# Side-by-side norm sums with DMA row broadcast, a new instruction order in the scan, and token groups interleaved in the phases around it

**Profile.** How to read it: one execution, slowest core, us unless ns; L and a number is a source line. 1 busy time by engine, 2 the same in 40 slices (tenths; PEclk the granted TensorE clock), 3 DMA queues, 4 the chain that set the end, 5 groups by cost and what they waited for, 6 DMA issues and landing times. The chain is left out here.

```text
span 9710.1 us, 429624 instructions
## 1 busy us (share of the span) xinstructions
PE 8398.4 (86%) x167672; PEld 5251.4 (54%) x167672; DVE 5715.4 (59%) x11558; ACT 5261.4 (54%) x10949; POOL 4471.8 (46%) x6506
## 2 busy tenths in 40 slices
PE   4688888888888888889888898988888988878888
PEld 2455555555555555555555555555555555553333
DVE  2566666666666666666666666666666666662111
ACT  1555656566556656555566556565656555651121
POOL 0455555555555555555555555555555555540000
PEclk7799999999999999998999999999989998989999
DMA  0221111212112112121222112221221111220000
GB/s 26 57 47 44 48 45 49 46 48 47 47 46 49 47 47 47 47 47 46 47 49 47 46 45 48 46 48 45 47 47 47 47 47 47 47 69 4 9 10 12
DMA packets 1048686, 419.42 MB, mean 43 GB/s; under 512 B 596160, under 2 KB 1045184, under 8 KB 1047248
## 3 DMA queue, kind: packets, MB, share of 16 engines
q1 hardware_dynamic: 1046192, 392.25, 17.0%
q0 software_dynamic: 1088, 4.26, 0.1%
HBM read 290.05 MB, written 42.73 MB: 34 GB/s over the span
## 5 line engine op out<-in xcount | busy, mean ns | idle before, releaser
L1224 POOL TENSOR_TENSOR KB<-KB,tot 128x256 f32<-128x256 f32 x1553 | 1521.6, 980 | 3620.7 <-PE bank L649 3009.0
L1302 DVE SCALAR_TENSOR_TENSOR acc<-bank,hp,acc 128x510 f32<-128x510 f32 (+2 forms) x2340 | 1734.1, 741 | 57.5 <-ACT hnew L941 2.2
L1367 DVE TENSOR_TENSOR QKF<-QKF,tot 128x512 f32<-128x512 f32 x1553 | 1064.1, 685 | 1121.8 <-PE bank L675 500.0
L606 PE MATMUL bank<-hn,w_qkv 128*128 (+1 forms) x3120 | 1570.8, 626 | 5.2 <-issue 2.4
L940 ACT ACTIVATE acc<-bank,hp 128x512 f32<-128x512 f32 x780 | 532.7, 683 | 598.1 <-PE bank L606 596.7
L606 PEld LDWEIGHTS bank<-hn,w_qkv 128*128 128x128 f32 x3120 | 535.3, 191 | 430.5 <-issue 383.7
L763 PE MATMUL bank<-R,F 128*128 128x128 f32 x2064 | 418.1, 333 | 345.3 <-DMA F<-BC 337.8
L1387 DVE TENSOR_TENSOR BC<-BC,bank 128x64 f32<-128x64 f32 x1034 | 228.5, 221 | 807.5 <-PE bank L697 784.7
L952 ACT ACTIVATE Zc<-bank 128x64 f32<-128x64 f32 x1035 | 233.0, 225 | 730.1 <-PE bank L685 717.5
L697 PEld LDWEIGHTS bank<-BC,Zc 32*32 32x32 f32 x33120 | 398.9, 113 | 397.4 <-issue 351.8
L697 PE MATMUL bank<-BC,Zc 32*32 32x16 f32 x33120 | 504.0, 186 | 100.0 <-issue 97.0
(11 more groups left out here) (215 smaller groups left out, 19317.7 us busy)
## 6 DMA issues: line engine op xcount, KB each, us to landing
bb<-beta_rows SPq DMA_DIRECT2D x520, 128.0 KB, 4.0
F<-BC SPq DMA_DIRECT2D x1548, 32.0 KB
states<-StC SPq DMA_DIRECT2D x290, 128.0 KB, 1.8
w_qkv<-in_L_attn_wv_dram SPq DMA_DIRECT2D x261, 128.0 KB, 2.3
w_qkv<-in_L_attn_wq_dram SPq DMA_DIRECT2D x261, 128.0 KB, 2.2
w_qkv<-in_L_attn_wk_dram SPq DMA_DIRECT2D x261, 128.0 KB, 2.2
StA<-states SPq DMA_DIRECT2D x259, 128.0 KB, 4.5
w_o<-in_L_attn_wo_dram SPq DMA_DIRECT2D x257, 128.0 KB, 2.2
```

The costliest lines, as they stand in the source:

```text
L606: mm = eng.matmul(rows("proj_" + "qkv"[n_]), w_qkv[:, n_, k, :], hn_v[:, k, :, cols], start=(k == 0), stop=(k == KD - 1))
L1224: eng.tensor_tensor(e_, e_, t_.to_broadcast([P, C, P // (2 * m), m]), ALU.mult).then_inc(ev[f"kb_mul{s}"], 1)
L1302: eng.scalar_tensor_tensor(dst, rows(bk)[:, :, 0:BLK - sh], hp[par][:, w_:w_ + 1], dst, ALU.mult, ALU.add).then_inc(ev[("tap_" if t_ < 2 e ...
L1367: eng.tensor_tensor(o_, o_, t_.unsqueeze(1).to_broadcast([P, 2, C * P // (2 * m), m]), ALU.mult).then_inc(ev[f"qk_up{s}"], 1)
```

**Timings so far.**

- median of 3 runs (lowest, highest): 9672.39 us (9641.81, 9674.25)
- profiled execution: its time / its span: 9711.84 us / 9710.1 us
- mean granted TensorE clock: 0.909
- PE busy: 8398.4 us (86%), 167672 instructions
- VectorE busy: 5715.4 us (59%)
- ScalarE busy: 5261.4 us (54%)
- GpSimd busy: 4471.8 us (46%)
- DMA, share of 16 engines: 17.0% (queue q1)

**Reference program.**

```python
h = layernorm(x) * (1 + ca) + sa               # x: (2, 2048, 256); sa..gb = silu(c) @ wmod
# attention block, input h
hn = rmsnorm(h, norm1_w)
q = short_conv(hn @ wq, conv_q); k = short_conv(hn @ wk, conv_k); v = short_conv(hn @ wv, conv_v)  # conv, then silu
g = -exp(A_log)[:, None] * softplus(hn @ f_a @ f_b + dt_bias)
beta = sigmoid(hn @ b_w)
q = l2norm(q) * 128 ** -0.5; k = l2norm(k)     # 32 heads of 128 channels
def step(St, inp):                             # scan over 2048 tokens
    qt, kt, vt, gt, bt = inp
    St = St * exp(gt)[..., None]
    err = einsum('bhk,bhkv->bhv', kt, St)
    St = St + bt[..., None, None] * kt[..., None] * (vt - err)[..., None, :]
    return St, einsum('bhk,bhkv->bhv', qt, St)
og = o * sigmoid(hn @ g_a @ g_b)
o = og * rsqrt(mean(og * og) + 1e-6) * onorm_w
y = h + o @ wo
y = y + silu(rmsnorm(y) @ w1) * (rmsnorm(y) @ w3) @ w2
x = x + ga * y
h = layernorm(x) * (1 + cb) + sb
x = x + gb * (fwht(silu(h @ W1.T) * (h @ W3.T)) @ W2.T)
```

**Patch.** The all-ones products of the scan become four products each, 32 stationary columns wide, one for each chunk, which write the four partition groups of one bank (128 columns instead of 512). Logarithm and exponential then work on 128x128 instead of 128x512. One row of each partition group goes to DRAM by DMA and comes back broadcast to all partitions by a second DMA. The output norm weight is multiplied into `w_o` by ScalarE, the product of the outputs with their norm moves from VectorE to GpSimd, and the start of QKF is split between VectorE (queries) and GpSimd (keys). All five engine orders of the scan and the PSUM bank of every product are new; ScalarE changes its function table four times a step instead of twice. The first and the third phase are unrolled over the groups, with double buffers; in the third the second feed-forward part of group g-1 runs between the first part of group g and that of group g+1, and the weight preparation comes after the first part of group 0.

```diff
 # scan, SyncE
+ def store_norms(row, src, made, out_, in_, t):
+     eng.wait_ge(ev[made], done(t))
+     eng.wait_ge(in_, 16 * free(t))
+     eng.dma_start(row.rearrange("a (c n) -> (a c) n", c=C), src[0:P:QUART, :]).then_inc(out_, 16)
+ def load_norms(row, dst, used, out_, in_, t):
+     eng.wait_ge(out_, 16 * done(t))
+     eng.wait_ge(ev[used], free(t))
+     eng.dma_start(dst[:, :, :].rearrange("p c n -> p (c n)"), row.broadcast_to([P, C * P])).then_inc(in_, 16)
...
 # scan, TensorE
  def key_sums(t):
      eng.wait_ge(ev["k_sq"], done(t))
-     eng.matmul(ps_of("kss")[:, :], ones[:, :], rk, start=True, stop=True).then_inc(ev["kss_mm"], 1)
+     for ch in range(C):
+         rw = slice(ch * QUART, (ch + 1) * QUART)
+         mm = eng.matmul(ps_of("kss")[rw, 0:P], ones[:, rw], ksq[:, ch, :], start=True, stop=True)
+     mm.then_inc(ev["kss_mm"], 1)
...
  def out_sums(i):
      eng.wait_ge(ev["zq_add"], done(i))
-     eng.matmul(ps_of("zss")[:, :], ones[:, :], zq[:, :, :], start=True, stop=True).then_inc(ev["zss_mm"], 1)
+     for ch in range(C):
+         rw = slice(ch * QUART, (ch + 1) * QUART)
+         mm = eng.matmul(ps_of("zss")[rw, 0:P], ones[:, rw], zq[:, ch, :], start=True, stop=True)
+     mm.then_inc(ev["zss_mm"], 1)
...
 # scan, GpSimd
  def key_hat(f):
-     eng.wait_ge(ev["rk_e"], done(f))
-     eng.tensor_tensor(k_, k_, rk, ALU.mult).then_inc(ev["k_hat"], 1)
+     eng.wait_ge(rk_in, 16 * done(f))
+     eng.tensor_tensor(k_, k_, rk[:, :, :], ALU.mult).then_inc(ev["k_hat"], 1)
+ def norm_out(i):
+     eng.wait_ge(zr_in, 16 * done(i))
+     eng.wait_ge(ev["z_sq"], done(i))
+     eng.tensor_tensor(z[:, :, :], z[:, :, :], zr[:, :, :], ALU.mult).then_inc(ev["zs_mul"], 1)
...
 # first phase, TensorE
- with eng.Fori(0, NG) as g:
-     ...
+ for i in range(-1, NG + 1):
+     if i + 1 < NG:
+         turn_x(i + 1)
+     if 0 <= i - 1:
+         low_rank(i - 1)
+     if i + 1 < NG:
+         sum_squares(i + 1)
...
 # third phase, TensorE (shortened)
+ for i in range(NG + 1):
+     if i < NG:
+         for f in range(FT):
+             go_up(ffn_a(i), f, w1_s, w3_s, h2)
+         go_down(ffn_a(i), w2_s)
+     if i == 0:
+         turn_weights()
+     for f in range(FT):
+         if i >= 1:
+             go_up(ffn_b(i), f, W1T, W3T, h3)
+         if f == 3 and i + 1 < NG:
+             total_1(i + 1)
+         if f == 4 and i < NG:
+             total_2(i)
+         if f == 6 and i < NG:
+             total_3(i)
+     if i >= 1:
+         go_down(ffn_b(i), W2T)
```

More of the change, by code:

```diff
@@ L110, in adaln_kernel, with two @@
             mag = sb(ph, "mag", [P, KD, B])
[L111 to L118, removed]
+            def two(name, shape):
+                return [sb(ph, f"{name}{i}", shape) for i in range(2)]
+            stats, mv, rs = two("stats", [P, SUB, 6]), two("mv", [P, SUB, 2]), two("rs", [P, SUB])
+            xh, sq, rr = two("xh", [P, SUB, D]), two("sq", [P, KD, GROUP]), two("rr", [P, GROUP])
+            bT, b1 = two("bT", [HTOT, GROUP]), two("b1", [HTOT, GROUP])
+            TR = ((0, 1), (6, 7))
             brow = sb(ph, "brow", [HTOT, B * S])
@@ L122, in adaln_kernel @@
             load_x = sem("load_x")
+            load_g = [sem(f"load_g{g}") for g in range(NG)]
             load_w = sem("load_w")
@@ L230, in _, with rsqrt_var @@
                     eng.wait_ge(consts, 3)
[L231 to L234, removed]
+                    def rsqrt_var(g):
                         eng.wait_ge(st_mv, g + 1)
-                        eng.activation(rs[:, :], mv[:, :, 1], ACT.Ln, bias=eps5[:, :]).then_inc(st_ln, 1)
+                        if g >= 2:
+                            eng.wait_ge(x_hat, g - 1)
+                        eng.activation(rs[g % 2][:, :], mv[g % 2][:, :, 1], ACT.Ln, bias=eps5[:, :]).then_inc(st_ln, 1)
@@ L255, in _ @@
+                    for i in range(-2, NG + 1):
+                        if 0 <= i < NG:
+                            rsqrt_mean(i)
+                        if i + 2 < NG:
+                            rsqrt_var(i + 2)
+                        if 0 <= i + 1 < NG:
+                            modulate(i + 1)
+                        if 0 <= i - 1:
+                            take_low(i - 1)
                 @block.vector
                 def _(eng):
-                    eng.wait_ge(mod_mm, 1)
-                    eng.tensor_copy(mod[:, :, :], bank[7][:, 0:6 * KD * B].rearrange("p (j b) -> p j b", b=B)).then_inc(mod_cp, 1)
@@ L275, in _, with modulation @@
[L275 to L281, removed]
+                    def modulation():
+                        eng.wait_ge(mod_mm, 1)
+                        eng.tensor_copy(mod[:, :, :], bank[7][:, 0:6 * KD * B].rearrange("p (j b) -> p j b", b=B)).then_inc(mod_cp, 1)
+                        eng.wait_ge(mod_cp, 1)
+                        n = 0
+                        for v in (CA, CB):
+                            eng.tensor_scalar(modv[:, v, :, :], modv[:, v, :, :], 1.0, None, ALU.add).then_inc(mod_steps, 1)
+                            n += 1
+                        for v in (GA, GBv):
+                            gv = modv[:, v, :, :]
+                            eng.tensor_scalar(sgn[:, :, :], gv, 0.0, 2.0, ALU.is_ge, ALU.mult).then_inc(mod_cp, 1)
+                            eng.scalar_tensor_tensor(mag[:, :, :], gv, -1.0, gv, ALU.mult, ALU.max).then_inc(mod_cp, 1)
+                            eng.wait_ge(mod_cp, 3 * (n - 2) + 3)
+                            eng.tensor_scalar(mag[:, :, :], mag[:, :, :], 0.25, None, ALU.max).then_inc(mod_cp, 1)
+                            eng.wait_ge(mod_cp, 3 * (n - 2) + 4)
+                            eng.scalar_tensor_tensor(gv, sgn[:, :, :], -1.0, mag[:, :, :], ALU.add, ALU.mult).then_inc(mod_steps, 1)
+                            n += 1
+                            eng.wait_ge(mod_steps, n)
+                        eng.wait_ge(negA_e, 1)
+                        eng.tensor_scalar(negA[:, :], negA[:, :], -1.0, None, ALU.mult).then_inc(mod_steps, 1)
@@ L282, in _, with statistics @@
+                    def statistics(g):
+                        eng.wait_ge(load_g[g], 16)
+                        if g >= 2:
+                            eng.wait_ge(st_ln, g - 1)
+                        for q in range(SUB):
+                            eng.bn_stats(stats[g % 2][:, q, :], xs[:, g * SUB + q, :]).then_inc(st_bn, 1)
                         eng.wait_ge(st_bn, (g + 1) * SUB)
-                        eng.sem_inc(waited, 1)
-                        for s in range(SUB):
-                            a = eng.bn_aggr(mv[:, s, :], stats[:, s, :])
+                        for q in range(SUB):
+                            a = eng.bn_aggr(mv[g % 2][:, q, :], stats[g % 2][:, q, :])
@@ L301, in _ @@
                         eng.wait_ge(b_exp, g + 1)
-                        eng.tensor_scalar(b1[:, :], bT[:, :], 1.0, None, ALU.add).then_inc(b_add, 1)
+                        if g >= 2:
+                            eng.wait_ge(b_done, g - 1)
+                        eng.tensor_scalar(b1[g % 2][:, :], bT[g % 2][:, :], 1.0, None, ALU.add).then_inc(b_add, 1)
                         eng.wait_ge(b_add, g + 1)
-                        eng.reciprocal(brow[:, tok], b1[:, :]).then_inc(b_done, 1)
+                        eng.reciprocal(brow[:, tok], b1[g % 2][:, :]).then_inc(b_done, 1)
+                    for i in range(-2, NG + 1):
+                        if 0 <= i < NG:
+                            normalise_h(i)
+                        if i + 2 < NG:
+                            statistics(i + 2)
+                            normalise_x(i + 2)
+                        if i == -2:
+                            modulation()
+                        if 0 <= i - 1:
+                            take_low(i - 1)
         end_phase()
@@ L424, in adaln_kernel @@
             spread_lo, spread_hi, inv64_in = (sem(n_) for n_ in ("spread_lo", "spread_hi", "inv64_in"))
+            rk_out, rk_in, zr_out, zr_in = (sem(n_) for n_ in ("rk_out", "rk_in", "zr_out", "zr_in"))
             waited = sem("waited2")
@@ L468, in loop @@
             def loop(eng, step, begin_block=None, end_block=None, turns=2):
-                for i in range(-6, 0):
+                for i in range(-5, 0):
                     step(i, i % 2)
@@ L499, in load_wo @@
                     def load_wo(t):
-                        eng.wait_ge(ev["wo_mm"], free(t))
+                        eng.wait_ge(ev["wo_sc"], free(t))
                         eng.sem_inc(waited, 1)
@@ L555, in _ @@
                         eng.sem_inc(e_, 48 * PRE)
+                    for e_ in (rk_out, rk_in, zr_out, zr_in):
+                        eng.sem_inc(e_, 16 * PRE)
                     eng.wait_ge(ready, N_READY)
@@ L560, in step @@
                     def step(i, par):
+                        if on(i + 1):
+                            load_wo(i + 1)
+                        if on(i + 5):
+                            load_w(0, i + 5)
+                        if on(i + 2):
```

(227 more changed lines are left out.)

698 lines of the change are left out of this document (347 added, 351 removed).

**Forecast.** The prediction took TensorE to bound the scan and summed 9672 - 300 (narrow sums) - 100 (new orders) - 165 (third phase) - 80 (first phase) = 9027 us; it predicted 9030 us, 8 times in 10 between 8830 and 9310 us.

**Effect.** Faster: a run takes 7.1% less time than it did.

| | before | after |
|---|---|---|
| median | 9670.86 us (4 runs) | 8981.23 us (4 runs, 8972.64 to 8991.29) |
| ratio, 95% interval | | 0.9293 [0.9272, 0.9315] |
| profiled execution: time / span | 9711.84 / 9710.1 us | 8986.99 / 8985.2 us |
| mean granted TensorE clock | 0.909 | 0.935 |
| PE busy | 8398.4 us (86%) | 7904.5 us (88%) |

The stages are cut in the timeline of each kernel: the first `hn`/`hfa` product starts at 284.94 and 163.62 us, the first load of `w1` is issued at 8703.31 and 8158.63 us. The scan gives 423 us of the 725 us between the two spans, the first phase 121 and the third 180.

The account below looks back on a forecast made before the run.

Parts of the forecast that it names:

- the first phase ends near 285 us and interleaving its eight groups saves 80 us: First phase: its end was read from GpSimd's share of the 250 to 500 us window; overlapping eight serial chains saves 80 us.
- the third phase saves 165 us: Third phase, about 1000 us: interleaved groups fill nearly all TensorE gaps and hide the Hadamard stage, 165 us less.
- narrow sums take 1.2 us of TensorE work off each step: Scan: two all-ones products take 2.17 us a step; replacements at 0.5 us each remove 1.2 us of TensorE work.
- a step gets shorter by that much, 300 us in all: Scan: the 1.2 us of TensorE work saved per step counts as time, 300 us over 256 steps.
- TensorE bounds the scan: Scan: TensorE, busy 1783 of 2000 us against VectorE's 1303, ScalarE's 1200 and GpSimd's 1066, sets its length.
- the new orders save 100 us: Scan: new engine orders take 0.4 us a step off TensorE's 3.5 us of idle time, 100 us.
- SyncE's queue could turn the change into a loss of 510 us in the scan: Scan: four more in-order transfers delay weight and spread transfers; step 34.3 us, total about 9940 us; slower by over 0.5%: 0.04.

**Why the prediction came out right in total and wrong in one large term.**

The prediction said 9027 us in its sum and 9030 us at the end, with a range from 8830 to 9310; measured were 8981 us. Point by point:

- **That the first phase ends near 285 us and interleaving its eight groups saves 80 us.** The end was right, 284.9 us; the saving was 121 us, half as much again.
- **That the third phase saves 165 us,** because TensorE was busy in only 248 of 300 us and interleaved groups fill the rest. Nearly right: 180 us, with TensorE busy 189 of 200 us afterwards. Both new phases, put around the old scan with nothing else changed, took the kernel from 9668 to 9387 us.
- **That narrow sums take 1.2 us of TensorE work off each step.** As busy time of the two groups, right: 2.17 us became 0.90.
- **That a step gets shorter by that much, 300 us in all.** This is the step that failed. The prediction read TensorE's 1783 busy of 2000 us as "TensorE bounds the scan" and took every microsecond of its work for a microsecond of the step. With the full-width products put back into the new scan, and the trip taken out (the store of the norms to DRAM and the broadcast load behind it), the kernel took 8907 us, about 75 us less than with the narrow ones. With the full-width products added ahead of the narrow ones, their result unused, it took 8976 us, no different from 8981: 2.5 us more of these products a step cost nothing. So in the new scan this term is worth nothing or less; what the narrow sums would give in the old one was not measured by itself.
- **That the new orders save 100 us.** Undersized in about the same measure. New orders and banks, with the old division of work and full-width sums, took the kernel from 9387 us (new phases around the old scan) to 8993; moving the start of the keys and the output norm from VectorE to GpSimd took it to 8907. The two errors cancel by luck: 400 us were forecast for the scan, 423 came.
- **That SyncE's queue could turn the change into a loss of 510 us in the scan.** It did not: the kernel with the four new transfers a step is 690 us faster than the one before, and with the four left out, and constants in place of the norms, it took 9093 us, no less. How they are placed matters. In the old order, with the trip put in and the key product moved to the start of the next step, VectorE waited up to 9.8 us a step for that product, and the kernel took 10924 us; GpSimd waited for the load only 1.7 us a step, so how much of the loss is the trip's and how much the move's is not shown.

**The main cause of the measured gain:** of the 7.1% the new orders and banks of the scan, with separate tiles for the squares and norms, give 3.7% (ratio 0.9701 to 0.9332), the interleaved phases 3.0% (1 to 0.9701), the work moved off VectorE 1.35% (0.9332 to 0.9197), and the narrow sums with their trip take 1.0% back (0.9197 to 0.9293).

Under the new orders TensorE waits less and its granted clock is higher. In this table, wide sums are the full-width ones of 512 columns, busy and idle time are those of the windows from 1000 to 7000 us, scaled to a step, and the share at 1.2 GHz is 2 x (1 - granted clock), as the clock has only the levels 1.2 and 2.4 GHz; a share is good to about a point.

| scan | step us | PE busy | PE idle | share at 1.2 GHz |
|---|---|---|---|---|
| before | 32.43 | 28.9 | 3.5 | 16% |
| new orders and banks, old division, wide sums | 30.72 | 27.9 | 2.9 | 7% |
| the same with work moved off VectorE | 30.54 | 28.1 | 2.4 | 9% |
| after (narrow sums, trip) | 30.79 | 27.3 | 3.5 | 13% |
| after with dead wide products | 30.75 | 28.5 | 2.2 | 8% |

The second row has the products of the first, and TensorE is busy 1 us less a step and idle 0.6 us less; that the busy time falls with the share at the lower clock fits, but how much of the step the clock gave is not shown. The third and fourth differ by the narrow sums and the trip: 0.8 us of busy time went, 1.1 us of idle time came, and the clock fell. The fifth has 2.5 us of unused products more than the fourth, and yet TensorE is busy only 1.2 us more and idle 1.3 us less, which fits the higher clock for the rest of its products. The step did not follow. So in the kernel after neither more TensorE work nor a higher clock moved the step; which waits hold it near 30.8 us these rows do not say.

One fall can be read in the kernel after. The timeline of TensorE (start us, length us, instructions):

```profile
3011.86 0.44 PE L823 MATMUL bank<-BC,Zc 32*32 32x16 f32 x32
3014.37 0.62 PE L856 MATMUL bank<-F,A 64*64 64x64 f32 x8 [2.07 <-issue]
...
3019.29 3.38 PE L728 MATMUL bank<-hn,w_qkv 128*128 x4
3022.46 0.94 PE L889 MATMUL bank<-R,F 128*128 128x128 f32 x4
3023.24 1.88 PE L728 MATMUL bank<-hn,w_qkv 128*128 x4
```

and the windows around it:

```profile
3012.00:3014.30 2.30, 0.30 (x32) 0.33 (x25) 2.10 (x5) 0.47 (x2) 1.17 (x1) 1.00 0.20 33
3014.30:3018.00 3.70, 3.49 (x123) 2.87 (x122) 0.89 (x2) 1.81 (x7) 1.66 (x4) 1.00 0.19 46
3018.00:3023.20 5.20, 4.54 (x44) 2.56 (x44) 3.97 (x8) 1.97 (x6) 4.03 (x6) 0.67 0.49 133
```

TensorE sits idle for 2.07 us, runs small products at the full clock for a while, and then the granted clock is 0.67 over 5.2 us; a projection half of four instructions takes 3.38 us in there and 1.88 us just after. In this one place, then, a gap shows twice, once as a wait and once in the long 512-column products that run at the lower clock behind it. The mean length of one projection instruction points the same way within the new orders: 694 ns in the kernel after, 620 ns with the unused products. It does not follow the clock across orders: before the change it was 623 ns at a granted clock of 0.92. The Trainium skill's page "TensorE: Matmul & The Clock Gate", section "What's actually happening", puts it that "the default state is throttled, and activity releases the throttle". By that rule removing work from an engine that already waits lowers its clock, and the runs with the new orders agree: the granted clock was 0.950, 0.957 and 0.961 in the three with wide products and 0.935 in the kernel after. The wide products alone do not make a high clock, as it was 0.919 with them in the old orders; and no run here shows that the lower clock of the kernel after costs time.

What stays open: orders, banks and the separate tiles were changed together and were not tried apart; which chain of waits now holds the step near 30.7 us, with TensorE busy between 27.3 and 28.5 us, was not isolated; why the narrow sums cost 75 us is not known, as the unused products restored the clock and not the time; and why the kernel without the trip came out slower than the one with it was not found.

**What to carry to other kernels.**

An engine that is busy 89% of a stage need not set its length: before pricing a change by the work that it takes off that engine, add work of that size whose result nobody reads, or ask which wait would end earlier. Here 2.5 us more a step cost nothing, and the narrow sums, 1.3 us shorter than the old ones, gained nothing. On TensorE look at the granted clock together with the busy share: with the same products, busy time was 28.9 us a step at a clock of 0.92 and 27.9 us at 0.965. Neither figure says by itself that the engine holds the step. A trip through DRAM for a broadcast can be nearly free where the orders leave time between the sum and its user: in the kernel after GpSimd waited for the two loads 15 and 38 us in 2000. A product that the next engine needs for its first pieces must not move late in its own engine's order: VectorE then waited 8.4 us a step, and the kernel took 13% longer.

**What the runs showed of the hardware that was not expected.**

- The same key sum of 512 columns took 71.0 / 62 = 1.15 us a step in the old scan and 93.2 / 66 = 1.41 us in the new one with the full-width sums, though the granted clock was higher there (0.96 against 0.92): the busy time of a group is not the cost of its products alone.
- Four 128x128 sums side by side in 32-wide parts of the array took 0.43 to 0.48 us, against 1.02 to 1.15 us for one of 512 columns in the old orders, a factor of 2.4, and against 1.10 to 1.41 us in the new orders, a factor of 2.6 to 3.0.
- Leaving out the two stores of four norm rows and the broadcast loads of 256 KB behind them (3.3 us to landing for the keys') did not make the kernel faster in the new order: 9009 to 9157 us without them, 8973 to 8991 with them.
- TensorE's granted clock rose from 0.935 to 0.957 when unused products were added, and the time stayed the same (8981 and 8976 us): here the lower clock went with slack and had no price that could be measured.
